# Moving the first image's V products and cutting the heavy jobs of a steady slot in two, in an attention and expert-mixture kernel

## The chip, the cores and the metric

The kernel runs on all 8 NeuronCores of one Trainium2 chip. Each core takes 2 of the 16 images, and no core waits for another. The metric is the device time of the slowest core in microseconds, as the median of several executions.

## What is computed

Per image the reference does a group norm, 8-head self-attention over 1024 positions with heads of 12 channels, a projection with a residual, a second group norm, and a mixture of four small two-layer experts with another residual. Cut to its core:

```python
x = x + attention(_gn(x))            # (16, 96, 32, 32), 8 heads of 12 channels
x = x + mixture(_gn(x))              # 4 experts, two of them weighed per position

attn = softmax(einsum('bhnd,bhmd->bhnm', q, k) * SCALE, -1)
out  = einsum('bhnm,bhmd->bhnd', attn, v)
out  = einsum('bnc,oc->bno', out, w_proj) + b_proj

hdn = relu(einsum('bchw,edc->ebdhw', x, w1) + b1)
y   = einsum('ebdhw,eod->ebohw', hdn, w2) + b2
out = einsum('ebohw,ebhw->bohw', y, coef)
```

## The kernel before

**Units and slots.** A unit is four heads, one half (512) of an image's queries and all 1024 keys. There are 8 units for the two images of a core. The work is written as a sequence of slots, numbered 8 to 74. A slot has two tasks at different places of the sequence:

- The *search* (slots 8 to 63): four score tiles of 128 queries x 512 keys (`score_m`, L853). VectorE reduces each to a maximum per query (L1433). When a unit's tiles are through (slots 15, 23, 31 and so on), VectorE negates and splits the maxima (`negate`, L1260 to L1263), TensorE turns them (`max` job, L713) and ScalarE copies them; they enter the scores as extra rows.
- The *attention* (slots 11 to 74, so 11 slots later): four score tiles of 128 keys x 512 queries (`score_t`, L839), their exponentials on ScalarE (L1122), and the products of the previous slot's exponentials with V (`prob_v`, L869), in two parts of 256 columns.

**The order in a slot** is a table, `SLOT_ORDER`: search 0, score 1, score 0, search 1, products part 0, *rest*, search 2, score 3, score 2, search 3, products part 1. "rest" stands for the jobs of the slot, if it has any, from `misc_jobs`. In slots 8 to 10, which have no attention yet, filler matmuls on constants (`keep_warm`, L645) stand between the searches. From slot 64 on `LATE_ORDER` holds: four scores, filler, both parts of the products, rest.

**The heavy jobs.** Four projections of the second image, `second` (slots 12, 14, 18, 26; L707 on TensorE, a copy on ScalarE L1028, then L1036 and, on GpSimd, L1568); V of the second image, `v` (slots 20 and 23; L697, copies L1021); the output projection `proj` (slots 35, 51 and 67; L721, VectorE adds it to X at L1287). V of the first image is made before slot 8, in the eight groups that search unit 0 (`search_group`).

**The ring.** Search tiles and the jobs of slots 8 to 63 take four PSUM banks in turn, in the order of the program: `SEARCH_RING`. The user at place p waits (`ring_free`) until the user at place p - 4 has left its bank: for a search tile when VectorE has reduced it (`max_done`), for a job when its copy or addition is done (`misc_out`).

**Before slot 8.** The group norm of the first image gives `xn`, half by VectorE (L1242) and half by ScalarE (L1094). The first searches run on TensorE, ScalarE and VectorE together, while SyncE's queue writes terms to DRAM and loads them back. Slot 8 cannot begin before the load `Ks<-k_terms` of unit 1 has landed.

**After slot 74.** The second half's sums, the last projection, the second norm (`mean` job, L639), the gates (L747 and VectorE's many small steps), the spreads of the weights over the channels (L765, four matmuls per half), the experts' second layer (`mix`, L788), and the last additions (L1373, L1377).

## Time and profile before

| | us |
|---|---|
| median of 3 runs, slowest core | 260.69 (260.6 to 271.34) |
| the profiled execution's own time | 259.83 |
| its span, slowest core (core 0) | 258.0 |
| spans of the 8 cores | 253.6 to 258.0 |
| busy in the span: TensorE / VectorE / ScalarE / GpSimd | 240.6 / 203.2 / 173.2 / 29.4 |

The span goes from a core's first to its last instruction; 1.83 us of the execution's time lie outside it. All rows are of core 0 of this execution, unless core 5, one of the shortest, is named. TensorE's busy time holds matmuls whose ends are modelled and which overlap, so a full share doesn't mean that it streams at its best.

### The profile page before, as it was taken

What the parts mean: (1) busy time and instruction counts of PE and PEld (TensorE: products, weight loads), DVE (VectorE), ACT (ScalarE), POOL (GpSimd) and SP (SyncE); (2) the same over time, 40 slices, a digit from 0 to 9 for tenths busy, and PEclk for the clock granted to TensorE, in tenths of its full rate; (3) what the DMA queues carried; (4) which work ended last, traced back from release to release, by engine and by line L of the source; (5) the groups of instructions that cost most, each with busy time, mean ns of one, the idle gap of its engine ahead of it and who ended that gap; (6) DMA issues with size and microseconds to landing.
All of it is one profiled execution on the core that took longest, in us unless ns stands there. A gap on an engine that the chain in (4) does not pass through costs nothing.

```text
span 258.0 us, 4796 instructions; the slowest of 8 cores (253.6 to 258.0 us)
## 1 busy us (share of the span) xinstructions
PE 240.6 (93%) x1818; PEld 97.6 (38%) x1823; DVE 203.2 (79%) x439; ACT 173.2 (67%) x339; POOL 29.4 (11%) x29
## 2 busy tenths in 40 slices
PE   5899979998999989999999999999998999999991
PEld 1333432333344333333343333334334433346461
DVE  5798758989888988998999998999993253627762
ACT  2277630787888888886888887787986677702620
POOL 0799000011010010010000020000001000000300
PEclk9999977999999999999999999999999999999999
DMA  5426724500860369154000010000001000000202
GB/s 132 92 46 149 146 45 145 122 3 2 283 127 0 107 144 146 44 176 93 3 3 5 3 44 3 1 4 2 5 3 46 0 0 3 0 3 1 61 12 62
DMA packets 9038, 14.60 MB, mean 57 GB/s; under 512 B 2760, under 2 KB 3976, under 8 KB 9008
## 3 DMA queue, kind: packets, MB, share of 16 engines
q1 hardware_dynamic: 8672, 14.11, 22.7%
q8 instruction: 16, 0.26, 0.4%
q10 hardware_dynamic: 336, 0.11, 0.2%
q14 instruction: 14, 0.11, 0.2%
HBM read 7.34 MB, written 6.60 MB: 54 GB/s over the span
## 4 chain that ended last, share of the span: by engine, by line
PE 54%; DVE 30%; DMA 5%; SPq 4%; issue 2%; ACT 2%; ACTq 0%; DVEq 0%
DVE hm L1433 25%; PE ps L869 14%; PE ps L853 10%; PE ps L839 7%; PE ps L788 4%; PE ps L645 3%; DMA Ks<-k_terms 3%; PE ps L754 2%; DMA place<-in_ident 2%; PE ps L945 2%; PE ps L707 2%; SPq L432 2%; PE ps L721 2%; PE ps L765 2%; PE ps L747 1%
## 5 line engine op out<-in xcount | busy, mean ns | idle before, releaser
L1122 ACT ACTIVATE probs<-ps 128x512 f32<-128x512 f32 x256 | 137.7, 598 | 34.7 <-PE ps L839 31.9
L1433 DVE TENSOR_REDUCE hm<-ps 128x1 f32<-128x512 f32 x224 | 138.0, 684 | 12.3 <-PE ps L853 12.1
L853 PE MATMUL ps<-Ks,Qs 64*128 64x512 f32 x224 | 83.9, 463 | 3.2 <-DMA Ks<-k_terms 1.9
L839 PE MATMUL ps<-Qs,Ks 64*128 64x512 f32 x256 | 85.3, 445 | 1.5 <-DVE hm L1433 1.2
L869 PE MATMUL ps<-probs,V 128*32 128x256 f32 x1024 | 79.3, 390 | 1.3 <-ACT acc_sb L1070 1.2
L853 PEld LDWEIGHTS ps<-Ks,Qs 64*128 64x128 f32 x224 | 34.3, 188 | 51.3 <-DVE hm L1433 32.1
L869 PEld LDWEIGHTS ps<-probs,V 128*32 128x32 f32 x1024 | 21.4, 108 | 44.4 <-issue 22.2
L839 PEld LDWEIGHTS ps<-Qs,Ks 64*128 64x128 f32 x256 | 34.3, 184 | 8.4 <-ACT probs L1122 5.6
L645 PE MATMUL ps<-warm 128*128 128x512 bf16 x54 | 18.2, 446 | 2.2 <-DVE eps L1488 1.6
L1550 POOL TENSOR_TENSOR on<-acc_sb,den 128x512 f32<-128x512 f32 x3 | 3.9, 1284 | 97.1 <-DMA den<-r_scratch 97.1
L1568 POOL TENSOR_TENSOR split<-on,split 128x512 f32<-128x512 f32 x4 | 5.1, 1268 | 66.6 <-ACT split L1036 66.6
L1313 DVE TENSOR_SCALAR split<-ps,b_sb 128x512 f32<-128x512 f32 x6 | 4.5, 751 | 9.4 <-PE ps L754 9.4
L1249 DVE CUSTOM_DVE_ANT_0 raise_by<-ps,raise_by 128x512 f32<-128x512 f32 x16 | 10.4, 684 | 1.7 <-ACT raise_by L1080 1.7
L645 PEld LDWEIGHTS ps<-warm 128*128 128x128 bf16 x59 | 5.0, 109 | 11.7 <-issue 6.9
L1080 ACT ACTIVATE raise_by<-ps 128x512 f32<-128x512 f32 x16 | 8.7, 598 | 0.3 <-PE ps L682 0.3
L1091 ACT CAST probs<-ps 128x512 fp32r<-128x512 f32 x8 | 4.7, 585 | 5.0 <-PE ps L670 5.0
L1588 POOL TENSOR_TENSOR res<-res,X 96x512 f32<-96x512 f32 x2 | 2.5, 1260 | 40.0 <-DVE res L1373 40.0
L670 PE MATMUL ps<-xn,w_first_sb 97*128 97x512 f32 x12 | 6.5, 633 | 0.4 <-DVE xn L1242 0.4
L754 PE MATMUL ps<-xn,w_sb 96*128 96x512 f32 x12 | 6.8, 644 | 0.0
L1576 POOL MEMSET Qs<- 128x1024 f32 (+2 forms) x3 | 6.2, 2088 | 0.0
L788 PE MATMUL ps<-probs,w_sb 128*96 128x256 f32 (+1 forms) x18 | 6.0, 462 | 0.0
L788 PE MATMUL ps<-split,w_sb 128*96 128x512 f32 x12 | 6.0, 608 | 0.0
(130 smaller groups left out, 176.6 us busy)
## 6 DMA issues: line engine op xcount, KB each, us to landing
Qs<-q_terms SPq DMA_DIRECT2D x14, 192.0 KB, 3.9
q_terms<-split SPq DMA_DIRECT2D x3, 896.0 KB, 5.1
Ks<-k_terms SPq DMA_DIRECT2D x6, 384.0 KB, 6.9
k_terms<-split SPq DMA_DIRECT2D x2, 448.0 KB, 3.9
k_terms<-split SPq DMA_DIRECT2D x4, 224.0 KB, 4.5
X<-in_x SPq DMA_DIRECT2D x4, 192.0 KB, 4.3
den<-r_scratch SPq DMA_DIRECT2D x3, 256.0 KB
out<-res SPq DMA_DIRECT2D x3, 192.0 KB, 2.1
```

The costliest lines, as they stand in the source:

```text
L645: pe.matmul(ps[:, bank, :], warm[:, 0:P], warm[:, P:], start=True, stop=True)
L670: mm = pe.matmul(ps[:, bank, :], w_first_sb[:, 0 if what == "q" else 1, pair, :], moving, start=True, stop=True)
L754: pe.matmul(ps[:, MISC, :], w1_sb[:, blk * P:(blk + 1) * P], xn[0:C, 0, half * HALF:(half + 1) * HALF], start=True, stop=True).then_inc(mi ...
L788: mm = pe.matmul(ps[0:C, Y_BANKS[n // BLK + last], cols], w2_sb[:, blk, :], hdn[b][:, blk, half * HALF + cols.start:half * HALF + cols.sto ...
L839: pe.matmul(ps[:, bank, :], Ks[r, b, g, j // 2, kt * P:(kt + 1) * P], Qs[r, b, half, g, j // 2, :], start=True, stop=True).then_inc(st_rea ...
L853: pe.matmul(ps[:, bank, :], queries, Ks[r, b, g, pair, kh * HALF:(kh + 1) * HALF], start=True, stop=True).then_inc(mx_ready, 1)
L869: mm = pe.matmul(ps[VW * j:VW * (j + 1), ACC, cols], V[b][:, kt, HG * g + j, :], probs[:, a % PROB_BUFS, j, cols], start=a % HSTEPS == 0 a ...
L1080: nc.scalar.activation(raise_by[:, r % RAISE_BUFS], ps[:, bank, :], ACT.Relu).then_inc(raised_by, 1)
L1122: nc.scalar.activation(probs[:, a % PROB_BUFS, i, :], ps[:, SCORE_BANKS[n], :], ACT.Exp, scale=SCALE).then_inc(exp_done, 1)
L1249: nc.vector.tensor_tensor_reduce(out=raise_by[:, r % RAISE_BUFS], in0=ps[:, bank, :], in1=raise_by[:, r % RAISE_BUFS], scale=1.0, scalar=L ...
L1433: nc.vector.tensor_reduce(hm[u % 2][:, j, pair, qt, kh:kh + 1], ps[:, bank_of("search", n), :], AX.X, ALU.max).then_inc(max_done, 1)
L1576: ins = nc.gpsimd.memset(units.bitcast(F32), 0.0)
```

## The change

- V of the first image leaves the stretch ahead of slot 8. Its two jobs are now in slots 9 and 10, as users of the ring; three filler matmuls stand where the first was, and none more where the second was.
- `SLOT_ORDER` gets an entry ("ahead", 0) at its front. `second`, `v` of the second image and `proj` (in slots under 64) are issued in two pieces, the first at "ahead", the second at "rest", and they take their ring place at "ahead", so before the slot's four searches. ScalarE takes their results where it did; VectorE does `proj`'s addition behind the slot's second reduction and not behind its fourth.
- `inverse(1)`, the norm of the second image (four small steps on VectorE), moves from ahead of slot 8's reductions to behind them. ScalarE and VectorE swap their halves of the first `xn`.
- The spreads: the weights are split into two float32r parts, with two more steps on VectorE (`gate_weights`), one more copy on ScalarE (`one_row_sb`, in slot 8), one more load, and the spread matmuls read float32r operands instead of f32 ones.
- From slot 64 on the products are one call of 512 columns; the wait for the filler's bank stands ahead of the filler and not ahead of the slot; three fillers more stand behind the first spreads.

```diff
+IN_TWO = ("second", "proj")
-SLOT_ORDER = (("search", 0), ("score", 1), ("score", 0), ("search", 1), ("products", 0), ("rest", 0),
+SLOT_ORDER = (("ahead", 0), ("search", 0), ("score", 1), ("score", 0), ("search", 1), ("products", 0), ("rest", 0),
               ("search", 2), ("score", 3), ("score", 2), ("search", 3), ("products", 1))
-LATE_ORDER = ... + (("warm", 2), ("products", 0), ("products", 1), ("rest", 0))
+LATE_ORDER = ... + (("warm", 2), ("products", 2), ("rest", 0))
-        put(UNIT - 2 + i, "v", 0, i)
+        put(UNIT + 1 + i, "v", 0, i)
+def in_two(job):
+    return job[0] in IN_TWO or job[0:2] == ("v", 1)
...
+            if what == "ahead":
+                order += [job for job in at.get(slot, ()) if in_two(job)]
             if what == "rest":
-                order += at.get(slot, ())
+                order += [job for job in at.get(slot, ()) if not in_two(job)]
...
+                    if piece == 0:
+                        turn("second", i)
+                    cols = slice(piece * HALF // 2, (piece + 1) * HALF // 2)
+                    mm = pe.matmul(ps[:, bank_of("second", i), cols], w_heads_sb[:, qk, :],
+                                   xn[0:C, 1, half * HALF + cols.start:half * HALF + cols.stop], start=True, stop=True)
+                    if piece == 1:
+                        mm.then_inc(misc_ready, 1)
...
+                        if what == "ahead":
+                            do_jobs(slot, (0,))
                         if what == "rest":
-                            do_jobs(slot)
+                            do_jobs(slot, (1, None))
...
                         act.wait_ge(gn_out, 2)
                         nc.scalar.activation(xn[0:C, 1, :], X[:, 1, :], ...)
+                        if mixing:
+                            act.wait_ge(w_in, W_ALL)
+                            nc.scalar.copy(one_row_sb[:], one_row_in[:]).then_inc(rows_spread, 1)
...
+                            if i == 1:
+                                do_jobs(slot, True)
                         if slot + 1 == steps_end(u):
                             negate(u)
-                    do_jobs(slot)
+                        if slot == UNIT:
+                            inverse(1)
+                    do_jobs(slot, False)
...
+                    link(nc.vector.tensor_tensor(scale[:, b], wts[:, b, 0], wts[:, b, 1], ALU.add))
+                    link(nc.vector.tensor_copy(scale_parts[:, b, 0].bitcast(F32R), scale[:, b]))
+                    nc.vector.tensor_tensor(scale_parts[:, b, 1], scale[:, b], scale_parts[:, b, 0],
+                                            ALU.subtract).then_inc(scale_ready, 1)
```

The line numbers of the changed kernel are higher: the search matmuls are L884 (L853 before), the scores L870 (L839), the products L900 (L869), `second` L724 (L707), `v` L711 (L697).

TensorE in slots 9 and 10, before: pairs of searches with filler between them.

```order
L853 MATMUL ps<-Ks,Qs 128x512 [waits max_done]
L853 MATMUL ps<-Ks,Qs 128x512 [waits misc_out]
L645 MATMUL ps<-warm 128x512 x2
L853 MATMUL ps<-Ks,Qs 128x512 [waits max_done] x2
L645 MATMUL ps<-warm 128x512 x3
L853 MATMUL ps<-Ks,Qs 128x512 [waits max_done] x2
L645 MATMUL ps<-warm 128x512 x2
L853 MATMUL ps<-Ks,Qs 128x512 [waits max_done] x2
L645 MATMUL ps<-warm 128x512 x3
```

The same in the changed kernel, up to the second V job.

```order
L884 MATMUL ps<-Ks,Qs 128x512 [waits max_done]
L884 MATMUL ps<-Ks,Qs 128x512 [waits misc_out]
L656 MATMUL ps<-warm 128x512 x2
L711 MATMUL ps<-wv_sb,xn 128x96 [waits max_done,misc_out,w_in]
L711 MATMUL ps<-wv_sb,xn 128x96 x3
L884 MATMUL ps<-Ks,Qs 128x512 [waits max_done] x2
L656 MATMUL ps<-warm 128x512 x3
L884 MATMUL ps<-Ks,Qs 128x512 [waits max_done]
L884 MATMUL ps<-Ks,Qs 128x512 [waits misc_out]
L656 MATMUL ps<-warm 128x512 x2
L711 MATMUL ps<-wv_sb,xn 128x96 [waits max_done,misc_out]
```

Four V matmuls have come in behind the filler of each slot, and the second search of slot 10 now waits for `misc_out`, the copy of V's first part.

ScalarE in the same slots of the changed kernel, where that copy stands.

```order
L1070 COPY mparts<-ps 32x128 [waits misc_ready]
L1156 ACTIVATE xn<-X,bi,sc 96x1024 [waits gn_out]
L1160 CAST one_row_sb<-one_row_in 16x768 [waits w_in]
L1050 COPY V0<-ps 128x4x4x12 [waits misc_ready,set_up]
L1050 COPY V0<-ps 128x4x4x12
```

Before, the two rows of L1021 for V stood ahead of `mparts`; now they are behind the normalisation of the second image, which waits for `inverse(1)` on VectorE, and behind the new cast.

TensorE in slot 14, before, from the second projection's job on to the next slot's first products.

```order
L707 MATMUL ps<-xn,w_heads_sb 128x512 [waits max_done,misc_out]
L853 MATMUL ps<-Ks,Qs 128x512 [waits max_done]
L839 MATMUL ps<-Qs,Ks 128x512 [waits exp_done] x2
L853 MATMUL ps<-Ks,Qs 128x512 [waits max_done]
L869 MATMUL ps<-probs,V0 32x256 x4
L853 MATMUL ps<-Ks,Qs 128x512 [waits max_done]
L839 MATMUL ps<-Qs,Ks 128x512 [waits exp_done] x2
L853 MATMUL ps<-Ks,Qs 128x512 [waits misc_out]
L869 MATMUL ps<-probs,V0 32x256 [waits exp_done]
```

The same slot in the changed kernel.

```order
L724 MATMUL ps<-xn,w_heads_sb 128x256 [waits max_done,misc_out]
L884 MATMUL ps<-Ks,Qs 128x512 [waits max_done]
L870 MATMUL ps<-Qs,Ks 128x512 [waits exp_done] x2
L884 MATMUL ps<-Ks,Qs 128x512 [waits max_done]
L900 MATMUL ps<-probs,V0 32x256 [waits exp_done]
L900 MATMUL ps<-probs,V0 32x256 x3
L724 MATMUL ps<-xn,w_heads_sb 128x256
L884 MATMUL ps<-Ks,Qs 128x512 [waits max_done]
L870 MATMUL ps<-Qs,Ks 128x512 [waits exp_done] x2
L884 MATMUL ps<-Ks,Qs 128x512 [waits misc_out]
L900 MATMUL ps<-probs,V0 32x256 x4
```

The search that waits for the job's copy (`misc_out`) was the second of the next slot; it is now the fourth of the job's own slot, three instructions behind the second piece.

## Rows read from the trace of the kernel before

**Rows 1.** The page: busy time of each engine.

```profile
PE 240.6 (93%) x1818; PEld 97.6 (38%) x1823; DVE 203.2 (79%) x439; ACT 173.2 (67%) x339; POOL 29.4 (11%) x29
```

**Rows 2.** Cores: span, mean granted clock.

```profile
core 0: 258.0 us, clock 0.986
...
core 5: 253.6 us, clock 0.998
```

**Rows 3.** Timeline, TensorE, slots 18 and 19: start, length, [idle before].

```profile
66.43 0.64 PE L869 MATMUL ps<-probs,V 128*32 128x256 f32 x8
67.00 1.13 PE L707 MATMUL ps<-xn,w_heads_sb 96*128 96x512 f32 x2
...
68.06 0.72 PE L839 MATMUL ps<-Qs,Ks 64*128 64x512 f32 x2
...
68.72 0.64 PE L869 MATMUL ps<-probs,V 128*32 128x256 f32 x8
...
69.29 0.73 PE L839 MATMUL ps<-Qs,Ks 64*128 64x512 f32 x2
```

**Rows 4.** Chain that ended last, from 132 to 147 us: start, length.

```profile
132.27 14.44 DVE hm L1433 x24
```

**Rows 5.** Timeline, VectorE and ScalarE, behind a heavy job (slots 18 and 23).

```profile
68.59 4.98 DVE L1433 TENSOR_REDUCE hm<-ps 128x1 f32<-128x512 f32 x8 [0.96 <-PE ps L853]
...
68.17 0.59 ACT L1028 COPY on<-ps 128x512 f32<-128x512 f32 x1 [0.69 <-PE ps L707]
...
74.20 0.54 ACT L1021 COPY V<-ps 128x192 f32<-128x192 f32 x2 [0.55 <-PE ps L697]
```

**Rows 6.** Timeline, TensorE, slots 35 and 36, which hold a projection.

```profile
113.67 0.49 PE L853 MATMUL ps<-Ks,Qs 64*128 64x512 f32 x1
...
118.39 0.50 PE L853 MATMUL ps<-Ks,Qs 64*128 64x512 f32 x1 [0.50 <-DVE X L1287]
118.82 0.64 PE L869 MATMUL ps<-probs,V 128*32 128x256 f32 x8
...
120.62 0.50 PE L853 MATMUL ps<-Ks,Qs 64*128 64x512 f32 x1
```

**Rows 7.** Timeline, TensorE of core 0, first search of slot 8.

```profile
35.87 0.79 PE L853 MATMUL ps<-Ks,Qs 64*128 64x512 f32 x2 [1.86 <-DMA Ks<-k_terms]
```

**Rows 8.** Timeline, TensorE of core 5, first searches of slots 8 and 11.

```profile
33.91 0.50 PE L853 MATMUL ps<-Ks,Qs 64*128 64x512 f32 x2 [0.77 <-DMA Ks<-k_terms]
...
40.77 0.50 PE L853 MATMUL ps<-Ks,Qs 64*128 64x512 f32 x1
```

**Rows 9.** Timeline, VectorE and ScalarE of core 5, slots 8 to 12.

```profile
34.54 10.92 DVE L1433 TENSOR_REDUCE hm<-ps 128x1 f32<-128x512 f32 x18
...
35.26 1.24 ACT L1130 ACTIVATE xn<-X,bi,sc 96x1024 f32<-96x1024 f32 x1
```

**Rows 10.** Timeline, TensorE, the end: spreads, mean, mixes.

```profile
232.26 1.98 PE L765 MATMUL ps<-scale_t,one_row_sb 8*96 8x128 f32 x16
...
234.41 0.28 PE L639 MATMUL ps<-placed,same 96*96 96x36 f32 x2
234.52 2.79 PE L788 MATMUL ps<-split,w_sb 128*96 128x512 f32 x6
...
248.91 1.11 PE L765 MATMUL ps<-scale_t,one_row_sb 8*96 8x128 f32 x8
249.95 2.83 PE L788 MATMUL ps<-probs,w_sb 128*96 128x256 f32 x12
```

**Rows 11.** Timeline, VectorE, the end: the statistics, and two linked gate steps.

```profile
233.82 0.19 DVE L1214 TENSOR_TENSOR placed<-stats,place 96x36 f32<-96x36 f32 x1
...
243.10 0.17 DVE L1359 TENSOR_SCALAR wts<-gt 128x8 f32<-128x8 f32 x1 [0.27 <-ACT gt L1064]
243.31 0.20 DVE L1360 RECIPROCAL wts<-wts 128x8 f32<-128x8 f32 x1
```

**Rows 12.** Windows, core 0: length, busy us (instructions) of each engine, clock, DMA.

```profile
36.00:38.00 2.00, 2.00 (x7) 0.66 (x7) 1.23 (x2) 0.12 (x1) 0.00 (x0) 0.50 0.00 0
```

**Rows 13.** Line L1263, last step of the negation: ns, least/median/longest.

```profile
L1263 DVE TENSOR_TENSOR negm_parts<-negm,negm_parts x8: 174/175/1244, 34.5 to 195.0; 128x16 f32<-128x16 f32 x8
```

More of the change, by code:

```diff
@@ L86 @@
 FIRST_MEANS = -5
[L88 removed]
+SLOT_ORDER = (("ahead", 0), ("search", 0), ("score", 1), ("score", 0), ("search", 1), ("products", 0), ("rest", 0),
               ("search", 2), ("score", 3), ("score", 2), ("search", 3), ("products", 1))
 SCORE_ORDER = tuple(j for what, j in SLOT_ORDER if what == "score")
[L91 removed]
+LATE_ORDER = tuple(("score", j) for j in SCORE_ORDER) + (("warm", 2), ("products", 2), ("rest", 0))
 def order_in(slot):
@@ L688, in search_group, with v @@
                                   Ks[r, 0, 0, pair, 0:HALF], start=True, stop=True).then_inc(mx_ready, 1)
-                def v(b, i):
+                def v(b, i, piece=None):
                     if b == 1:
                         pe.wait_ge(xn_ready, 1)
-                    turn("v", b, i)
+                    elif i == 0:
+                        pe.wait_ge(w_in, W_ALL)
+                    if piece != 1:
+                        turn("v", b, i)
                     n = KT // 2
-                    for k in range(n):
+                    for k in range(n) if piece is None else range(piece * n // 2, (piece + 1) * n // 2):
                         kt = i * n + k
@@ L698, in v, with second @@
                                        start=True, stop=True)
-                    mm.then_inc(misc_ready, 1)
-                def second(i):
+                    if piece != 0:
+                        mm.then_inc(misc_ready, 1)
+                def second(i, piece):
                     qk, half, _ = SECOND[i]
@@ L705, in second @@
                         pe.wait_ge(xn_ready, 1)
-                    turn("second", i)
-                    pe.matmul(ps[:, bank_of("second", i), :], w_heads_sb[:, qk, :], xn[0:C, 1, half * HALF:(half + 1) * HALF],
-                              start=True, stop=True).then_inc(misc_ready, 1)
+                    if piece == 0:
[4 more added lines that the diff above has]
+                    if piece == 1:
+                        mm.then_inc(misc_ready, 1)
                 def max_(m):
@@ L714, in max_, with proj @@
                                  negm_parts[m % 2][:].rearrange("p j k t -> p (j k t)"), identity[:]).then_inc(misc_ready, 1)
-                def proj(hh):
+                def proj(hh, piece=None):
                     if hh < OWN * HALVES - 1:
                         pe.wait_ge(on_ready, hh + 1)
-                    turn("proj", hh)
-                    pe.matmul(ps[0:C, bank_of("proj", hh), :], wp_sb[:], on[hh % HALVES][:],
-                              start=True, stop=True).then_inc(misc_ready, 1)
+                    if piece != 1:
+                        turn("proj", hh)
+                    cols = slice(0, HALF) if piece is None else slice(piece * HALF // 2, (piece + 1) * HALF // 2)
+                    mm = pe.matmul(ps[0:C, bank_of("proj", hh), cols], wp_sb[:], on[hh % HALVES][:, cols],
+                                   start=True, stop=True)
+                    if piece != 0:
+                        mm.then_inc(misc_ready, 1)
                 def den_():
@@ L805, in run_pass, with do_jobs, in_steady @@
                         "count": count}
-                def do_jobs(slot):
+                def do_jobs(slot, pieces=(None,)):
                     for job in jobs.get(slot, ()):
-                        does[job[0]](*job[1:])
+                        for piece in pieces:
+                            if (piece is not None) == in_steady(slot, job):
+                                does[job[0]](*job[1:], *(() if piece is None else (piece,)))
+                def in_steady(slot, job):
+                    return UNIT <= slot < ALL and in_two(job)
                 def arrived_(b, half, g):
@@ L869, in prob_v @@
                         mm = pe.matmul(ps[VW * j:VW * (j + 1), ACC, cols], V[b][:, kt, HG * g + j, :],
-                                       probs[:, a % PROB_BUFS, j, cols], start=a % HSTEPS == 0 and part == 0,
-                                       stop=a % HSTEPS == HSTEPS - 1 and part == 1)
-                    if part == 1:
+                                       probs[:, a % PROB_BUFS, j, cols], start=a % HSTEPS == 0 and part != 1,
+                                       stop=a % HSTEPS == HSTEPS - 1 and part != 0)
+                    if part != 0:
                         mm.then_inc(pv_done, 1)
@@ L919, in run_pass @@
                             prob_v(a - 1, i)
+                        if what == "ahead":
+                            do_jobs(slot, (0,))
                         if what == "rest":
-                            do_jobs(slot)
+                            do_jobs(slot, (1, None))
                 keep_warm(3, WARM_BANK)
-                for part in range(2):
-                    prob_v(ALL - 1, part)
+                prob_v(ALL - 1, 2)
                 done, spreads = 0, 0
@@ L1386, in run_pass, with do_jobs @@
                         "inverse den": inverse_den, "gate": gate, "hidden": hidden, "count": count}
-                def do_jobs(slot):
+                def do_jobs(slot, two=None):
                     for job in jobs.get(slot, ()):
-                        if job[0] in does:
+                        if job[0] in does and (two is None or two == (slot < ALL and in_two(job))):
                             does[job[0]](*job[1:])
@@ L1424, in run_pass @@
                 negate(0)
-                inverse(1)
                 for slot in range(UNIT, SLOTS + 1):
```

49 lines of the change are left out of this document (23 added, 26 removed).

## The prediction

> **What bounds the kernel now.** I began with the page: TensorE is busy 93% of the span, VectorE 79%, so neither is plainly the bound [rows 1]. Next the cores: core 0 took 258.0 us at a mean granted clock of 0.986, core 5 253.6 at 0.998 [rows 2]. Then the timeline, slot by slot, which says what sets the pace.
>
> In a steady slot TensorE issues scores, products, scores, products. From 68.06 to 69.29 is half a slot, 1.23 us, so a slot takes it 2.47 us [rows 3]. VectorE reduced 24 tiles in 14.44 us where it was the chain [rows 4]: 0.60 us a tile, 2.41 us a slot. The two engines are thus loaded almost alike, with TensorE 0.06 above. A heavy job comes on top on TensorE: the projection at 67.00 is followed by the scores at 68.06, so 1.06 us, and VectorE stood idle for 0.96 us behind it [rows 3, 5]. That idle time looks like the thing to win. But VectorE was idle because TensorE had more to do, not because the order was bad: around the job TensorE shows no gap at all (66.43, 67.00, 68.06, 68.72, 69.29 follow each other at the pace of the work) [rows 3]. Cutting a job that sits on the engine that is short of time gives nothing back.
>
> **The V products of the first image.** Before slot 8 TensorE ends its filler at 34.01 and waits 1.86 us for the keys' load to land [rows 7]; on core 5 it waits 0.77 us [rows 8]. So V lay beside a transfer and cost nothing, and taking it away starts slot 8 no earlier. In slots 9 and 10 it costs. I work it out from core 5, whose clock was full there, with times counted from slot 8's first search (33.91). Before, slot 11 began at 40.77, that is at 6.86 [rows 8]. Now:
> - VectorE takes the first tile at 0.53, four tiles of 0.60 till 2.9, and then the inverse that used to stand ahead of them, some 0.8 us (four linked steps of 0.2, as [rows 11]): the second image's norm is there at 3.7.
> - ScalarE then normalises for 1.24 us [rows 9], to 5.0, and does the new cast. No row has it; between the copy of 512 elements (0.59) [rows 5] and the 1024 of the normalisation (1.24), 768 make about 0.9: 5.9. Only then comes the copy of V's first part, 0.54 as for the second image [rows 5]: 6.4.
> - TensorE reaches V at 3.2, ends it at 4.26, and would issue slot 10's second search at 5.55. That search waits for the copy, so 6.4. Two fillers, V's second part (1.06), two searches and three fillers follow: slot 11 begins at about 9.6 and not at 6.86.
> VectorE, which lagged TensorE by half a microsecond there, loses less: I take **+2.2 us**, with ends 1.0 (the lag hides more) and 2.8.
>
> **The second projections, four jobs.** The job's two pieces of 256 columns: at least 0.47 us each (twelve records, so six matmuls of two passes, in 2.83 us, one behind the other [rows 10]), at most 0.67. A pass of 512 columns took 0.53 in the job [rows 3] and 0.46 in a series of six (2.79 us [rows 10]); if the 0.07 of standing alone stays and the 0.46 halves, a piece of two passes takes 0.60, and I take that: 1.20 instead of 1.06, **+0.14** each. The Trainium skill, "TensorE: Matmul & The Clock Gate", section "Back-to-back issue gap", has a full-clock matmul cost its columns over 2.4 GHz and 2.5 ns more; by that, halving would add 0.01 us to a job and not 0.14, and over eight jobs the sum would be 1 us lower. The trace doesn't agree: a pass of the same columns took 0.53 us alone and 0.46 in a series [rows 3, 10].
>
> The larger item is a wait. The job now takes its ring place ahead of the slot's four searches, so the fourth search reuses its bank and must wait for ScalarE's copy. The copy began 0.11 us behind the scores that follow the job and took 0.59 [rows 3, 5]; with a signal of 0.05 the bank is free 0.75 us after the second piece. TensorE wants it after 0.33. The wait is not covered by anything, since TensorE issues in order, with the second part of the products behind it, whose place then slips from 0.66 to about 1.17 (a search issued alone took 0.43 to the products, 118.39 to 118.82 [rows 6]). So **+0.50** each. Together 0.64, for three jobs, and 0.5 in slot 12, where VectorE still lags: **+2.4 us**. Bounds 0.8 and 2.9.
>
> **V of the second image, two jobs.** Eight records are cut four and four, which adds little (0.04); the copy takes about 0.54, so the same wait is 0.45: **+1.0 us** for both.
>
> **The output projection, slots 35 and 51.** Here the order wins something. Before, the bank came free only after VectorE had reduced two more tiles: TensorE idled 0.50 us behind VectorE's addition. Slots 35 and 36 took 6.95 us (113.67 to 120.62) [rows 6], against 4.93 for two plain ones. Now: pieces 1.20, and the fourth search waits for the addition (0.11 + 0.60 + 0.05 against 0.33, and the pair broken up), 0.5: 6.65. **-0.5 us** for both, between -1.0 and +0.3.
>
> **Slot 64 on.** The order of four scores changes banks, and the scores must wait for slots' last reductions one by one; I expect +0.3, and -0.2 from the joined products. Small: **+0.1**.
>
> **The end.** The statistics were ready at 234.01 but the mean's matmul ran at 234.41, behind the spreads [rows 10, 11]. If float32r needs one record for two, 1.98 us become 1.0, and even with three more fillers the mean runs 0.3 earlier; the last spread (1.04 us from 248.91 to 249.95 [rows 10]) gives 0.5. Two more linked steps of 0.21 [rows 11] delay the count by 0.4. Sum **-0.4 us**. No row shows a float32r matmul of 128 columns; if it took as long as the f32 pair, the fillers come on top and it is +1.0. The swap of the halves of `xn` starts TensorE earlier, but the difference on GpSimd needs both halves as before: 0 to -0.4, I take 0.
>
> **Sum:** 2.2 + 2.4 + 1.0 - 0.5 + 0.1 - 0.4 = +4.8 on the profiled 259.83: 264.6. The median shown is 0.86 above that execution, which gives 265.5 from it. I say **265.0**.
>
> **Rivals.**
> - *The pieces cover each other.* If TensorE isn't the bound in the job's slot but VectorE is, with banks in hand, each gap of about 1 us on TensorE becomes two of 0.6 that VectorE crosses on tiles already there. For it: 0.96 us of idle per job, eight jobs. Against it: no gap on TensorE in [rows 3]. It would give 0.5 us per job, so -4.0 instead of +2.9, with +2.2 for V and -0.3 for the rest: 258.6, faster than before. It decides for this if TensorE's plain slot can go under VectorE's 2.41. I give it 8%.
> - *Only the waits are missing:* the copy is quicker than TensorE comes to the fourth search, and the pieces cost nothing. Then V's move alone is left: 259.8 to 260.7, plus 2.2, minus about 1: 261.5. 20%. The change then doesn't do what it says, since the pieces neither help nor hurt.
> - *The clock.* TensorE loses 1.7 us of work ahead of slot 8, so it idles some 3.5 us on core 0 and 2.5 on core 5. On core 0 an idle 1.86 us went with a fall to 0.50, so 1.2 GHz [rows 7, 12]; on core 5, with 0.77 us [rows 8], the mean stayed at 0.998. From slot 8's start to the end core 0 took 222.1 us (258.0 less 35.87) and core 5 219.7 (253.6 less 33.91): the fall costs 2.4. The slowest core has it already, so my sum holds if every core falls alike. If the slow stretch lasts longer, as V now lies in it, another 2.4 come on top: 267.4. 20%.
> - *A collision moves.* In slot 15 the last step of the negation took 1.24 us where the median is 0.18 [rows 13]. If timing shifts it, -1.1; if another boundary gets one, +1.1. It widens the range and is no case of its own.
>
> **How the numbers follow.** The forecast 52%, the rivals 8, 20 and 20. The range goes from 261.0, which takes in most of the second rival, to 268.0. This measurement can tell about 2% (5.2 us) from no change. Faster by that means under 255.5, which no case gives: 0.02. Slower means over 265.9: the clock's rival, and a third of the forecast: 0.36. Within: 0.62.
>
> **What would show it.** Right, if in the changed trace the fourth search of slots 12, 14, 18, 20, 23 and 26 waits for ScalarE, job slots take about 4.1 us (3.5 before), slot 11 starts over 9 us after slot 8, and the mean at the end runs sooner. Wrong, if job slots take 3.5 or less, or if plain slots shrink under 2.47, which would mean that something other than TensorE's work set that pace.

## The result and the profile after

The changed kernel took 265.79 us (median of 4 runs, 265.37 to 268.15), the kernel before 260.64 beside it: a ratio of 1.025, 95% interval 1.015 to 1.035. The profiled execution took 266.2 us. The forecast was 265.0. Medians below take in every run, ratios only the undisturbed ones, and in a profile with one core far from the other seven (core 2 of `v_back`) the others are read.

The cores of the changed kernel: span and mean granted clock (before: [rows 2]).

```profile
core 0: 264.4 us, clock 0.969
...
core 5: 260.7 us, clock 0.987
```

Its page, busy time of each engine (before: [rows 1]).

```profile
PE 247.1 (93%) x1721; PEld 98.4 (37%) x1727; DVE 205.2 (78%) x443; ACT 174.5 (66%) x340; POOL 29.5 (11%) x29
```

TensorE is busy 6.5 us longer, VectorE 2: the shares say nothing of the place. Stages do. I cut each core's span at slot 8's first search and at VectorE's first reduction of slots 11, 34 and 63 (us):

| core, kernel | to slot 8 | 8 to 11 | 11 to 34 | 34 to 63 | 63 to end | span |
|---|---|---|---|---|---|---|
| core 5 before | 33.91 | 7.88 | 65.55 | 80.32 | 65.90 | 253.6 |
| core 5 after | 34.78 | 10.38 | 69.52 | 79.86 | 66.19 | 260.7 |
| core 0 before | 35.87 | 10.14 | 65.78 | 80.29 | 65.87 | 258.0 |
| core 0 after | 34.08 | 14.53 | 69.73 | 79.85 | 66.22 | 264.4 |

The middle stages agree to some 0.05 us on the cores of each kernel, but for core 0 and, before, core 3, which take 0.2 more in slots 11 to 34. So two stages lose: slots 8 to 11, on each core by another amount, and slots 11 to 34, by 3.95 to 3.97. Slots 34 to 63 win 0.46.

**Slots 11 to 34: the heavy jobs.** TensorE of core 5, slot 14, from the first piece on (start, length, operation); it answers to [rows 3].

```profile
53.01 0.70 PE L724 MATMUL ps<-xn,w_heads_sb 96*128 96x256 f32 x2
53.64 0.49 PE L884 MATMUL ps<-Ks,Qs 64*128 64x512 f32 x1
...
54.87 0.70 PE L724 MATMUL ps<-xn,w_heads_sb 96*128 96x256 f32 x2
...
55.50 0.72 PE L870 MATMUL ps<-Qs,Ks 64*128 64x512 f32 x2
56.24 0.50 PE L884 MATMUL ps<-Ks,Qs 64*128 64x512 f32 x1
56.67 0.64 PE L900 MATMUL ps<-probs,V 128*32 128x256 f32 x8
```

ScalarE there, and VectorE behind each piece (last bracket: idle before, and what ended it), against [rows 5].

```profile
54.26 1.08 ACT L1148 ACTIVATE probs<-ps 128x512 f32<-128x512 f32 x2 [0.33 <-PE ps L870]
55.60 0.59 ACT L1057 COPY on<-ps 128x512 f32<-128x512 f32 x1 [0.26 <-PE ps L724]
...
54.17 1.29 DVE L1464 TENSOR_REDUCE hm<-ps 128x1 f32<-128x512 f32 x2 [0.57 <-PE ps L884]
56.03 1.44 DVE L1464 TENSOR_REDUCE hm<-ps 128x1 f32<-128x512 f32 x2 [0.57 <-PE ps L884]
```

A piece takes 0.63 (53.01 to 53.64, 54.87 to 55.50), two 1.26 against 1.06 whole. The copy ends at 56.19, and the fourth search stands alone at 56.24, where elsewhere it follows its slot's third search by 0.33 (here it would be 55.83). The products are 1.17 behind the third search, which is issued with the scores at 55.50, and not 0.66. From the first piece to the next slot's first search (57.24) it is 4.23; 4.1 was forecast. VectorE, idle 0.96 once per job before, is now idle 0.57 twice. The first loss falls into the slot ahead, by the cut at VectorE's reductions: slots 13 and 14 took 3.09 and 3.61, 6.70 together, against 2.46 and 3.52, 5.98 before.

**Slots 8 to 11: V, the norm and the clock.** TensorE of core 5, from slot 8's first search to slot 11's, against [rows 8]; then VectorE's last step of the norm and ScalarE behind it, against [rows 9].

```profile
34.78 0.50 PE L884 MATMUL ps<-Ks,Qs 64*128 64x512 f32 x2 [3.04 <-DMA Ks<-k_terms]
...
41.58 0.51 PE L884 MATMUL ps<-Ks,Qs 64*128 64x512 f32 x2
...
44.60 0.50 PE L884 MATMUL ps<-Ks,Qs 64*128 64x512 f32 x1
```

```profile
38.90 0.16 DVE L1265 SCALAR_TENSOR_TENSOR bi<-mv,sc 96x1 f32<-96x1 f32 x1
...
39.09 1.24 ACT L1156 ACTIVATE xn<-X,bi,sc 96x1024 f32<-96x1024 f32 x1 [2.48 <-DVE bi L1265]
40.24 0.81 ACT L1160 CAST one_row_sb<-one_row_in 16x768 fp32r<-16x768 f32 x1
40.96 0.51 ACT L1050 COPY V<-ps 128x192 f32<-128x192 f32 x2
```

TensorE now waits 3.04 us for the keys, and the load still ends the wait. Slot 11 begins 9.82 behind slot 8 (44.60 less 34.78). Then the clock, in windows of core 0 (length, busy us of PE, PEld, DVE, ACT, POOL, granted clock, DMA share, GB/s), against [rows 12], and of core 5.

```profile
35.00:37.00 2.00, 2.00 (x9) 0.73 (x7) 2.00 (x4) 0.26 (x1) 0.00 (x0) 0.79 0.01 2
37.00:40.00 3.00, 3.00 (x12) 2.20 (x12) 1.97 (x7) 1.96 (x2) 0.00 (x0) 0.50 0.62 182
...
46.00:49.00 3.00, 2.67 (x10) 1.12 (x9) 1.68 (x3) 0.61 (x3) 0.00 (x0) 0.50 0.39 79
```

```profile
34.00:44.00 10.00, 9.22 (x42) 4.52 (x43) 6.99 (x15) 3.11 (x7) 0.00 (x0) 0.83 0.30 95
```

All eight cores now fall to 0.50 (1.2 GHz), at some point between 34 and 38 us, behind waits for the keys of 1.73 to 3.20 us (core 0 2.65, core 5 3.04). Seven come back within 3 to 7 us and take 10.4 to 11.7 for slots 8 to 11; core 0 stays at 0.50 from 36 to almost 50 and takes 14.53. On core 5 the copy of V ends at 41.47, and slot 10's second search, at 41.58, hardly waits. Slot 8 took 3.84 us there (2.46 before): 0.75 of it is the norm's four steps, as `v_back` shows at full clock (3.21), and 0.63 the slow clock, which hid the wait I had forecast.

**The end**, TensorE of core 0 (spreads, fillers, mean) and VectorE's statistics, against [rows 10, 11].

```profile
238.67 0.89 PE L790 MATMUL ps<-scale_t,one_row_sb 16*96 16x128 f32 x8
239.72 0.81 PE L656 MATMUL ps<-warm 128*128 128x512 bf16 x3 [0.16 <-issue]
240.47 0.36 PE L650 MATMUL ps<-placed,same 96*96 96x36 f32 x2
```

```profile
240.22 0.19 DVE L1243 TENSOR_TENSOR placed<-stats,place 96x36 f32<-96x36 f32 x1
```

The spreads halved, 0.89 against 1.98 with half the records. The mean runs 0.06 us behind its statistics, not 0.40.

**Slot 64: what V's two places in the ring do later.** TensorE of core 5 in the changed kernel, first scores of slot 64, and the same in `v_back`, which differs only by V's place and the fillers that stood for it. The first reduction of slot 63 starts at 194.53 and at 191.44.

```profile
195.21 0.50 PE L870 MATMUL ps<-Qs,Ks 64*128 64x512 f32 x1
196.46 1.09 PE L870 MATMUL ps<-Qs,Ks 64*128 64x512 f32 x3 [0.76 <-DVE hm L1464]
```

```profile
192.11 1.17 PE L870 MATMUL ps<-Qs,Ks 64*128 64x512 f32 x4
```

The second and third score of slot 64 take over two banks of the search ring, and each waits until VectorE has reduced the last search tile in its bank. With V's jobs in the ring every later user sits two banks further on, so these banks last held the third and fourth tile of slot 63, and not the first and second. The scores wait for VectorE's last reductions, and all that follows comes 1.02 us later: VectorE's last addition starts 61.14 us behind slot 63's first reduction, and 60.12 in `v_back`. It is the same on every core with full clock there. The kernel before waited for the third tile ahead of the slot anyway; with V's move alone the addition comes 0.35 later (61.62 in `v_only`, 61.27 before).

### The profile page after: what moved, and what is told of

It is laid out like the page before. It is cut to its first block, busy times and chain, and to the rows that moved or that the text cites. A ratio compares the mean times of both kernels' runs of the same rounds, so it can differ in the third digit from the quotient of the medians.

```text
span 264.4 us, 4612 instructions; the slowest of 8 cores (260.7 to 264.4 us)
## 1 busy us (share of the span) xinstructions
PE 247.1 (93%) x1721; PEld 98.4 (37%) x1727; DVE 205.2 (78%) x443; ACT 174.5 (66%) x340; POOL 29.5 (11%) x29
## 4 chain that ended last, share of the span: by engine, by line
PE 55%; DVE 28%; POOL 5%; DMA 5%; issue 2%; ACT 2%; SPq 0%; ACTq 0%; POOLq 0%; DVEq 0%
DVE hm L1464 21%; PE ps L900 16%; PE ps L884 13%; PE ps L870 7%; PE ps L656 4%; PE ps L813 3%; DMA Ks<-k_terms 3%; PE ps L777 2%; POOL Qs L1611 2%; PE ps L711 2%; POOL Ks L1648 2%; PE ps L724 2%; DMA place<-in_ident 2%; PE ps L742 2%; PE ps L770 1%
## 5 line engine op out<-in xcount | busy, mean ns | idle before, releaser
L1464 DVE TENSOR_REDUCE hm<-ps 128x1 f32<-128x512 f32 x224 | 139.5, 683 | 18.3 <-PE ps L884 17.7
L884 PE MATMUL ps<-Ks,Qs 64*128 64x512 f32 x224 | 86.4, 469 | 3.3 <-DMA Ks<-k_terms 2.6
L870 PE MATMUL ps<-Qs,Ks 64*128 64x512 f32 x256 | 86.7, 449 | 0.9 <-DVE hm L1464 0.8
L900 PE MATMUL ps<-probs,V 128*32 128x256 f32 (+1 forms) x928 | 79.2, 413 | 1.2 <-ACT acc_sb L1099 1.2
L884 PEld LDWEIGHTS ps<-Ks,Qs 64*128 64x128 f32 x224 | 35.2, 190 | 50.2 <-DVE hm L1464 27.8
L870 PEld LDWEIGHTS ps<-Qs,Ks 64*128 64x128 f32 x256 | 35.0, 186 | 8.3 <-ACT probs L1148 5.6
L900 PEld LDWEIGHTS ps<-probs,V 128*32 128x32 f32 x928 | 18.3, 107 | 41.6 <-issue 26.2
L656 PE MATMUL ps<-warm 128*128 128x512 bf16 x57 | 20.0, 465 | 3.2 <-DVE eps L1523 1.6
L1278 DVE CUSTOM_DVE_ANT_0 raise_by<-ps,raise_by 128x512 f32<-128x512 f32 x16 | 10.4, 684 | 0.9 <-ACT raise_by L1109 0.9
L711 PEld LDWEIGHTS ps<-wv_sb,xn 96*128 96x128 f32 x32 | 6.0, 262 | 2.4 <-issue 2.2
L711 PE MATMUL ps<-wv_sb,xn 96*128 96x96 f32 x32 | 6.5, 354 | 0.0
```

What stands on the lines that cost most here:

```text
L656: pe.matmul(ps[:, bank, :], warm[:, 0:P], warm[:, P:], start=True, stop=True)
L711: mm = pe.matmul(ps[:, bank_of("v", b, i), k * C:(k + 1) * C], xn[0:C, b, kt * P:(kt + 1) * P], wv_sb[:], start=True, stop=True)
L870: pe.matmul(ps[:, bank, :], Ks[r, b, g, j // 2, kt * P:(kt + 1) * P], Qs[r, b, half, g, j // 2, :], start=True, stop=True).then_inc(st_rea ...
L884: pe.matmul(ps[:, bank, :], queries, Ks[r, b, g, pair, kh * HALF:(kh + 1) * HALF], start=True, stop=True).then_inc(mx_ready, 1)
L900: mm = pe.matmul(ps[VW * j:VW * (j + 1), ACC, cols], V[b][:, kt, HG * g + j, :], probs[:, a % PROB_BUFS, j, cols], start=a % HSTEPS == 0 a ...
L1278: nc.vector.tensor_tensor_reduce(out=raise_by[:, r % RAISE_BUFS], in0=ps[:, bank, :], in1=raise_by[:, r % RAISE_BUFS], scale=1.0, scalar=L ...
```

## The experiments

Eleven kernels ran. "Whole" means that a heavy job is one piece. Stages are in us, each from undisturbed cores; "8 to 11" is given at full clock; "63 to addition" goes from slot 63's first reduction to the start of VectorE's last addition.

| kernel | 8 to 11 | 11 to 34 | slots 34 to 36 | 11 to 63 | 63 to addition | median, ratio to before (95%) |
|---|---|---|---|---|---|---|
| before | 7.86 | 65.54 | 9.36 | 145.85 | 61.27 | 260.64 |
| after | 9.74 | 69.51 | 9.15 | 149.38 | 61.14 | 265.79, 1.025 (1.015 to 1.035) |
| `v_back` | 8.54 | 69.40 | 9.15 | 149.32 | 60.12 | 262.45, 1.006 (0.999 to 1.013) |
| `whole` | 9.74 | 66.00 | 9.36 | 146.33 | 61.14 | 262.38, 1.008 (1.003 to 1.013) |
| `piece_early` | 9.74 | 67.33 | 8.94 | 146.78 | 61.14 | 262.78, 1.010 (1.004 to 1.016) |
| `cut_in_place` | 9.74 | 66.03 | 9.36 | 146.35 | 61.14 | 261.71, 1.005 (0.999 to 1.011) |
| `whole_ahead` | 9.75 | 69.84 | 9.36 | 150.16 | 61.15 | 266.3, 1.024 (1.017 to 1.031) |
| `after_filled` | 9.74 | 69.50 | 9.15 | 149.38 | 61.14 | 265.53, 1.017 (1.007 to 1.027) |
| `copy_first` | 9.75 | 65.54 | 9.36 | 145.84 | 61.14 | 261.49, 1.008 (1.004 to 1.012) |
| `v_only` | 9.12 | 66.00 | 9.36 | 146.31 | 61.62 | 262.73, 1.010 (1.004 to 1.016) |
| `joined` | 7.87 | 65.54 | 8.57 | 143.86 | 60.11 | 257.85, 0.981 (0.975 to 0.987) |
| `joined_filled` | 7.86 | 65.54 | 8.56 | 143.86 | 60.10 | 256.20, 0.984 (0.976 to 0.992) |
| `before_filled` | 7.86 | 65.54 | 9.36 | 145.85 | 61.26 | 259.96, 1.001 (0.998 to 1.003) |

### `v_back`: V of the first image ahead of slot 8 again

```diff
-        put(UNIT + 1 + i, "v", 0, i)
+        put(UNIT - 2 + i, "v", 0, i)
...
-                        keep_warm(3, SC)
+                        do_jobs(UNIT - 2)
+                        keep_warm(2, SC)
+                do_jobs(UNIT - 1)
```

> The changed kernel with V of the first image made ahead of slot 8 again, all else as changed. My theory (V lay beside the keys' load, costs 1 us a job in slots 9 and 10, and its absence ahead of slot 8 lets the clock fall): from slot 8's first search to slot 11's first reduction 7.9 to 8.7 us on a core with full clock, against 10.4 to 10.7 in the changed kernel, fewer cores with a slow clock, and the whole 2.5 to 4 us shorter than changed: 262 to 263. Rival (the pieces alone make the loss, V is neutral): 265 to 266, slots 8 to 10 as changed.

Slots 8 to 11 took 8.54, 1.20 less than in the changed kernel at full clock; slots 11 to 34 took 69.40, 0.11 less; and behind slot 63 it won the 1.02 shown above. The median fell by 3.3 us, more than these 2.3. The clock makes a part at least: a window of the same place on core 5 shows 1.00, where the changed kernel had 0.83.

```profile
34.00:44.00 10.00, 9.72 (x41) 3.79 (x39) 9.76 (x20) 4.28 (x7) 0.00 (x0) 1.00 0.44 130
```

### `whole`: no job in two pieces, ring place at "rest" again

```diff
 def in_two(job):
-    return job[0] in IN_TWO or job[0:2] == ("v", 1)
+    return False
...
```

By this VectorE's addition of `proj` is late again too.

> The changed kernel with every heavy job issued whole at the old place, its ring place too, and the projection's addition late as before; V of the first image stays in slots 9 and 10. My theory (TensorE is the bound in the job's slot): slot 14 takes 3.5 us against 4.23, slots 35 and 36 together 6.95 against 6.15 to 6.7, slots 12 to 34 together 4 us less, the whole 3.5 us shorter than changed: 262.3. Rival (the pieces cost nothing and something else, as the banks' new turn, makes the loss): 265 to 266, slot 14 stays at 4.2.

Slots 11 to 34 fell from 69.51 to 66.00: 3.5 of the 3.97 hang on the split jobs and their ring place. The 0.46 that remain lie between slots 11 and 14 (8.13 against 7.67 before), where `v_only` has them too. They come of the cut: at slot 11 VectorE's reductions were 1.02 behind TensorE's searches before and are 0.56 behind with V in slots 9 and 10, and from slot 15 on 0.53 in both. TensorE itself takes 11.68 from slot 11 to 15 in all three. So they are a part of V's delay that VectorE's lag had covered up to slot 11.

### `piece_early`: the second piece ahead of the first products

```diff
-SLOT_ORDER = (("ahead", 0), ..., ("search", 1), ("products", 0), ("rest", 0),
+SLOT_ORDER = (("ahead", 0), ..., ("search", 1), ("second piece", 0), ("products", 0), ("rest", 0),
...
+                        if what == "second piece":
+                            do_jobs(slot, (1,))
```

> The changed kernel with the second piece ahead of the first products and not behind them, so that the copy has 0.57 us more before the fourth search wants the bank. The pieces are still two at two places, the ring as changed. My theory (0.63 us a piece, and a wait of 0.5 for the copy): the wait goes, slot 14 takes 3.7 us (4.23 changed, 3.5 before), slots 12 to 34 together 3 us less than changed, the whole 263. Rival (the cut alone costs the time, the wait is hidden behind work that must be done anyway): slot 14 stays over 4.1 and the whole at 265 to 266.

TensorE of core 0, slot 14.

```profile
50.52 0.70 PE L724 MATMUL ps<-xn,w_heads_sb 96*128 96x256 f32 x2
...
51.81 0.70 PE L724 MATMUL ps<-xn,w_heads_sb 96*128 96x256 f32 x2
...
53.00 0.49 PE L884 MATMUL ps<-Ks,Qs 64*128 64x512 f32 x1
...
53.38 0.49 PE L884 MATMUL ps<-Ks,Qs 64*128 64x512 f32 x1
53.81 0.64 PE L900 MATMUL ps<-probs,V 128*32 128x256 f32 x8
```

The fourth search comes 0.38 behind the third, so the wait is all but gone. Slots 11 to 34 took 67.33: 2.2 less than the changed kernel, so the wait cost 0.36 a job; still 1.33 more than `whole`, 0.22 a job for six jobs: the second piece standing alone (0.20) is nearly all of it.

### `cut_in_place`: both pieces, one behind the other, at the old place

```diff
-                        if what == "ahead":
-                            do_jobs(slot, (0,))
                         if what == "rest":
-                            do_jobs(slot, (1, None))
+                            do_jobs(slot, (0, 1, None))
```

> The changed kernel with both pieces issued one behind the other at the old place, ring place as before: the cut alone. My theory (each piece costs about 0.1 more than its columns, less when the next has the same shape): slot 14 takes 3.6 to 3.7 us, the whole 262.5 to 263.2. Rival (the cut is free, as a matmul costs its columns and next to nothing more): slot 14 takes 3.5 as before. Rival (the cut costs most of the loss): 4.0 and more.

I had expected the cut to have a price of its own. It has none: TensorE of core 1, slot 14, has all four records together, and the next search 1.06 later, as with a whole job [rows 3].

```profile
55.77 1.13 PE L722 MATMUL ps<-xn,w_heads_sb 96*128 96x256 f32 x4
56.83 0.50 PE L882 MATMUL ps<-Ks,Qs 64*128 64x512 f32 x1
```

So halving the columns is free in a series, and what costs 0.20 is that the second piece stands alone between matmuls of another kind. By the rule of the Trainium skill that the prediction cites ("TensorE: Matmul & The Clock Gate", section "Back-to-back issue gap"), the cut adds some 0.01 us to a job, an estimate; in a series the trace agrees, and at two places it does not.

### `whole_ahead`: the job whole, at the slot's front

The ring place is ahead of the searches as in the changed kernel; ScalarE's copy stays in its program at "rest".

```diff
-                            do_jobs(slot, (0,))
+                            do_jobs(slot, ("all",))
                         if what == "rest":
-                            do_jobs(slot, (1, None))
+                            do_jobs(slot, (None,))
```

> The changed kernel with each heavy job issued whole at the front of its slot; ring place and VectorE's early addition as changed. My theory now (the loss is the wait for the copy plus 0.2 us for a second stand-alone piece, not the cut and not the ring place): slot 14 as long as before, 3.5 us together with what the job shifts, slots 11 to 34 66.0 us (69.5 changed, 66.0 with the jobs whole at the old place), slots 34 to 36 9.0 against 9.36. Rival (the ring place ahead costs in itself): slots 11 to 34 over 67.5.

My expectation fell: 69.84, as slow as the changed kernel without any piece. TensorE and ScalarE of core 1, slot 14.

```profile
51.82 1.13 PE L724 MATMUL ps<-xn,w_heads_sb 96*128 96x512 f32 x2
...
54.10 0.50 PE L884 MATMUL ps<-Ks,Qs 64*128 64x512 f32 x1
...
55.11 0.50 PE L884 MATMUL ps<-Ks,Qs 64*128 64x512 f32 x1 [0.28 <-ACT on L1057]
...
53.50 1.09 ACT L1148 ACTIVATE probs<-ps 128x512 f32<-128x512 f32 x2 [0.76 <-PE ps L870]
54.47 0.59 ACT L1057 COPY on<-ps 128x512 f32<-128x512 f32 x1
```

The job is through at 52.87, but ScalarE's copy stands behind two exponentials in its own order. ScalarE waits for their scores until 53.50 with the copy's data at hand, and copies at 54.47; the fourth search is at 55.11, not at 54.43. By its number the rival that I had named, a price of the ring place itself, would hold (over 67.5); the next run tells the two apart.

### `copy_first`: the same, with ScalarE's copy at its slot's front

```diff
...
+                        if what == "ahead":
+                            do_jobs(slot, True)
                         if what == "rest":
-                            do_jobs(slot)
+                            do_jobs(slot, False)
```

> The changed kernel with each heavy job whole at the front of its slot, as in the run before, and ScalarE's copy of it moved to the front of the slot too, ahead of the two exponentials it stood behind. My theory (the fourth search waits for the copy, and the copy waited for its turn on ScalarE): slots 13 and 14 together 6.0 us (6.75 without, 5.98 in the kernel before), slots 11 to 34 66.0 us (69.8 without), and the whole 3 to 4 us less than 266.3. Rival (the ring place ahead of the searches costs in itself, whatever the copy does): slots 11 to 34 stay over 69.

The same slot on core 1.

```profile
51.30 1.12 PE L724 MATMUL ps<-xn,w_heads_sb 96*128 96x512 f32 x2
...
53.58 0.49 PE L884 MATMUL ps<-Ks,Qs 64*128 64x512 f32 x1
...
53.92 0.39 PE L884 MATMUL ps<-Ks,Qs 64*128 64x512 f32 x1
...
52.46 0.59 ACT L1057 COPY on<-ps 128x512 f32<-128x512 f32 x1 [0.24 <-PE ps L724]
```

Slots 11 to 34 took 65.54, to the hundredth what the kernel before takes. One move of ScalarE's copy gave 4.3 us back in this stage, so in `whole_ahead` the wait for it was the whole loss. Against `whole`, which has V's move and the jobs at rest (66.00), it is 0.46 less, all of it ahead of slot 15: there the front makes good what V's move had cost. From slot 15 to 34 the two agree to 0.01, so with no wait left the place of the job gains nothing there. Nor does it help the projections: slots 34 to 36 took 9.36 although VectorE adds early, since the bank is now wanted earlier too. TensorE of core 1, slot 35:

```profile
115.06 0.49 PE L884 MATMUL ps<-Ks,Qs 64*128 64x512 f32 x1 [0.51 <-DVE X L1318]
```

### `after_filled`: the changed kernel with 11 fillers ahead of slot 8, not 3

```diff
-                keep_warm(3, SC)
+                keep_warm(11, SC)
                 for slot in range(UNIT, SLOTS):
```

> The changed kernel with 11 filler matmuls in place of 3 ahead of slot 8, some 1.7 us more of work beside the wait for the keys. My theory (the slow clock behind slot 8's start comes from TensorE having nothing to do there): no granted clock of half between 34 and 44 us on most cores, slot 8's first search to slot 11's first reduction 9.7 us on each of them (10.4 to 14.5 changed), the whole 1.5 to 3 us shorter than changed: 263. Rival (the clock falls for another reason): falls stay and the time stays at 265.8.

TensorE of core 1 ahead of slot 8, and in slot 10, then the window of this place.

```profile
30.63 2.32 PE L656 MATMUL ps<-warm 128*128 128x512 bf16 x10
33.82 0.50 PE L884 MATMUL ps<-Ks,Qs 64*128 64x512 f32 x2 [0.86 <-DMA Ks<-k_terms]
...
39.48 1.01 PE L884 MATMUL ps<-Ks,Qs 64*128 64x512 f32 x2
```

```profile
34.00:44.00 10.00, 9.96 (x50) 5.13 (x49) 8.46 (x17) 3.54 (x8) 0.00 (x0) 1.00 0.41 126
```

No core fell there; all eight took 9.74 to 9.76. At full clock the wait for V's copy shows: slot 10's two searches took 1.01 together and not 0.50. But the median hardly moved (263 was expected). Four cores fell later, near 200 us, where two did in the changed kernel: slot 63 to the end took 67.4 to 69.0 on these four and 65.8 to 66.1 on the others.

### `v_only`: the kernel before with V's move alone

```diff
-        put(UNIT - 2 + i, "v", 0, i)
+        put(UNIT + 1 + i, "v", 0, i)
```

> The kernel before with the move of the first image's V alone: in slots 9 and 10, three fillers where its first part was. My theory: V costs 1.2 us in slots 9 and 10 with full clock (slot 8's search to slot 11's reduction 9.1 against 7.9), and the emptier wait for the keys brings half the clock on most cores, another 0.7 to 4 us there: 262 to 263.5. Rival (V's move is neutral, what slots 8 to 11 lost came from the inverse behind slot 8): 260 to 260.5, that stage 7.9.

Two cores took 9.12 from slot 8 to 11, four 13.6, two 9.27 and 10.64. So V's move costs 1.26 us at full clock and up to 5.8 where the clock falls with it, 0.46 more in slots 11 to 14, and 0.35 behind slot 63. The waits for the keys were 1.44 to 2.58 us, and the wait's length alone doesn't say who falls: core 4, with 2.58, kept 1.00. The norm's move (with the new cast on ScalarE) makes the other part: 9.74 less 9.12, and `v_back`'s 8.54 less 7.86, so 0.6 to 0.7.

### `joined`: what was left over put together

From the changed kernel: V back, jobs whole and at rest, the norm ahead of slot 8, but VectorE's addition of `proj` behind its slot's second reduction; the float32r spreads and joined products stay.

```diff
-    return job[0] in IN_TWO or job[0:2] == ("v", 1)
+    return False
...
+                inverse(1)
...
-                        if job[0] in does and (two is None or two == (slot < ALL and in_two(job))):
+                        if job[0] in does and (two is None or two == (slot < ALL and job[0] == "proj")):
```

> What the experiments leave of the change: V of the first image ahead of slot 8, the inverse ahead of slot 8's reductions, all heavy jobs whole at the old place, but VectorE's addition of the projection behind the second reduction, the float32r spreads and the joined products. My theory: slot 8 to 11 7.9 us, slots 34 to 36 9.0 to 9.2 (9.36 before), slot 63 to the end 64.7 (65.8 before), so 1.3 to 1.7 us less than before on a core with full clock; 258.5 to 259.5 against 260.4. Rival (the small gains are lost in what the clock does): same as before within 0.5.

TensorE and VectorE of core 4, slot 35, against [rows 6], where TensorE idled 0.50 behind the addition.

```profile
110.47 1.10 PE L742 MATMUL ps<-on,wp_sb 128*96 128x512 f32 x2
...
112.72 0.49 PE L884 MATMUL ps<-Ks,Qs 64*128 64x512 f32 x1
...
113.06 0.39 PE L884 MATMUL ps<-Ks,Qs 64*128 64x512 f32 x1
...
111.60 0.69 DVE L1321 TENSOR_TENSOR X<-ps,X 96x512 f32<-96x512 f32 x1 [0.55 <-PE ps L742]
```

The median of ten runs is 257.85 us, 2.0 under the 259.84 of before beside it. The ratio of 0.981 rests on four of the ten (253.4 to 256.4). The early addition gives 1.0 us a projection (slots 35 and 36 0.8 of it), so 2.0 in slots 11 to 63. From slot 63 on it took 65.0 against 65.85, and up to the last addition 60.11 against 61.27, as in `v_back`: 0.71 of this is won up to slot 74's first score, where the scores of slot 64 no longer wait, and 0.45 behind it.

### `joined_filled`: the same with 7 fillers ahead of slot 8, and `before_filled`

```diff
-                keep_warm(3, SC)
+                keep_warm(7, SC)
                 for slot in range(UNIT, SLOTS):
```

> The same with 7 fillers in place of 3 ahead of slot 8, so that TensorE idles 0.9 us less there. If an idle wait of 1 to 2 us there is what lets the clock of the slowest core fall in the kernel before too, 1 to 2 us less than without the fillers: 257 to 258. If the fillers end after the keys have landed on some cores, slot 8 starts up to 0.4 us later there. Rival: no difference.

> The kernel before with 7 fillers in place of 3 ahead of slot 8 and nothing else. If the slowest core's slow clock behind the wait for the keys is what the fillers prevent, 0.5 to 2 us less than before: 258.5 to 259.5. Rival (the falls come from elsewhere): within 0.3 us of before.

In both, all eight cores took 7.85 to 7.87 from slot 8 to 11; before, core 0 took 10.14. `joined_filled` has the lowest median, 256.20; its interval overlaps that of `joined`, so the fillers' own share isn't shown. `before_filled` contradicts what I expected of it: 259.96, no change. Again four cores fell late, two near 200 us and two near 235 (63 to the end 67.2 to 69.4), and set the slowest core. The same fall in `joined_filled`, core 2, behind the gate's narrow matmuls:

```profile
192.00:206.00 14.00, 13.66 (x65) 4.78 (x64) 3.60 (x16) 7.10 (x16) 0.59 (x1) 0.76 0.01 2
```

```profile
192.18 1.95 PE L770 MATMUL ps<-gw_sb,xn 96*128 96x4 f32 x16
```

In the 13 profiles 31 stretches at half clock begin between 190 and 214 us, and 27 of them 0.1 to 1.4 us behind the end of these 16 matmuls of 4 columns. The other four are all in kernels with V in the ring, 2.6 to 2.9 us behind slot 63's first reduction, so just behind slot 64's wait. Most cores go through both places without a fall. Why some fall there stays open; no kernel was run for it.

## Why the prediction held, and where it didn't

The total of +4.8 came close to the medians' +5.15, but not each of its terms, and in two places errors cancelled: in the clock and at slot 64.

- **What bounds the pace: right.** TensorE's work sets it. Each piece became an idle 0.57 on VectorE; the rival of pieces that cover each other would have shown slots under 3.5. `whole`, `cut_in_place` and `copy_first` come out within 0.5 us of before's 65.54, with the job whole or cut, at the slot's front or at rest.
- **The wait for ScalarE's copy: right, its price too high.** The bank's free time and the search were forecast: products at 1.17 instead of 0.66, measured 1.17 (the 0.05 for a signal, which no row had shown, is 56.19 to 56.24). But taking the wait away gave back 0.36 a job (`piece_early`), not 0.50. `copy_first` shows the cause. What I had not seen is that the copy's place in ScalarE's own order decides, as `whole_ahead` shows, not the 0.59 it takes.
- **The price of a cut: size and reason off.** I said 0.14, from a pass that has a fixed 0.07. Measured 0.20 for two places, and 0 in one. The six jobs came to 3.51 against 3.4 forecast (69.51 less `whole`'s 66.00); the rest of the stage's 3.97 is V's 0.46.
- **V and the norm: right up to slot 11, and missed behind slot 63.** With the clock at full, slots 8 to 11 cost 1.88 and slots 11 to 14 0.46 more, together 2.34 (forecast 2.2); the discount for VectorE's lag was paid back in slot 12. About 0.6 to 0.7 of it is the norm's. The prediction counted nothing for the two places that V takes in the ring: 1.02 at slot 64. In `after_filled` the chain of norm, normalisation, cast and copy runs as forecast: the normalisation starts 3.74 us after the first search (3.7), the copies are done at about 6.1 (6.4), and slot 11's first search is at 9.20 (9.6).
- **The clock: the step that failed.** The idle times were forecast as 3.5 us on core 0 and 2.5 on core 5, and were 2.65 and 3.04. The sum assumed that the slowest core had the fall already and that all cores would lose alike. All eight fell; core 5, at full clock before, lost 0.6 to it, and core 0's stretch lasted until 49 us and cost it 2.5 more than V and the norm (14.53 less 10.14 is 4.39). That is the clock rival's 2.4, which I had given 20%. It hardly shows in the total because core 0's first search came 1.79 us earlier in this execution: with that start the span would have been 1.79 longer. That the total fits so well is luck in this part.
- **The projection: right in size.** -0.5 forecast (the prediction's own 6.95 and 6.65 give -0.6 for two), -0.46 measured in slots 34 to 63. But the win comes of the early addition with the job at rest (-2.0, `joined`). The pieces and the place at the slot's front eat most of it, and the front alone eats all (`copy_first`).
- **Slot 64 on: mis-sized twice, and the two cancel in part.** Forecast +0.1 (+0.3 for waits on slot 63's last reductions, -0.2 for the joined products). Up to slot 74's first score it was +0.31 (30.69 us behind slot 63's first reduction, 30.38 before): V's shift of the ring +1.02, the new late order -0.71 (29.67 in `v_back`). The two are not independent, since before, slot 64 waited in any case.
- **The end: right.** Forecast -0.4. From slot 74's first score to VectorE's last addition it took 30.45 against 30.89, -0.44: mean closer behind its statistics, spreads at half. The stretch from the end of that addition to the span's end varies from core to core (3.90 to 4.25 before, 3.74 to 4.81 in the changed kernel), so no change of it can be read from one core, and what it consists of I didn't settle.

**The account.** From before to after at full clock, up to the last addition: V 1.26 and 0.46, the norm 0.6, the pieces and their ring place 3.5, the projections -0.46, from slot 63 on V's shift of the ring +1.02 and the rest -1.16, together 5.3. Taken back from the changed kernel alone, V is worth 1.20, 0.11 and 1.02, as its price in slots 11 to 14 depends on the pieces there. The clock's share differs from core to core, and before, the slowest core had one of 2.3 already.

## What to carry to other kernels

Before moving a job to an earlier place in a ring of banks, follow its consumer through that engine's own order: a bank is free when the copy's turn comes, not when its data are there. Cutting or moving a job on the engine that has no spare time cannot win; look for the place where that engine really idles (here, half a microsecond behind an addition, worth 1.0 us a projection when the addition is moved and the job is not). A job that joins a ring moves every later user to another bank: ask who meets whom where the ring ends (here 1.0 us, more than fifty slots on). And work that seems to lie free beside a load may be what keeps TensorE's clock up, so check all cores' clocks, not the slowest one's.

## What the runs showed of the hardware

- A job of 512 columns cut in two costs nothing in series (1.06 us either way), and 0.20 when the halves stand between other matmuls.
- A float32r spread of 128 columns left one record for two of f32: 0.89 us for 8 against 1.98 for 16.
- With TensorE idle for 1.73 to 3.20 us ahead of slot 8 all eight cores of the changed kernel fell to 1.2 GHz; with 0.24 to 0.93 (`after_filled`) none did. In `v_only` and `whole` five of sixteen cores kept full speed with waits of 1.44 to 2.58, and before, a core with 1.14 fell and one with 1.18 did not. The stretch at 1.2 GHz lasted from some 3 to some 14 us on the cores of one execution.
- Mending that fall moved no median by itself (`after_filled`, `before_filled`): other falls, behind 190 us, set the slowest core.
- In slot 15 the last step of the negation still took 1.25 us where the median is 0.18 [rows 13], in the changed kernel as before.
